# ScalarE writes the attention mask into the score banks, on a reordered first stage

**Trace summary.** One profiled execution on the slowest core, in us unless ns is written; L12 is line 12 of the kernel. 1 busy time (PEld: TensorE's weight loads), 2 busy tenths in 40 slices (PEclk: granted clock), 3 DMA queues, 4 the chain that ended last, 5 costly groups with the idle time before them and its releaser, 6 DMA issues.

```text
span 544.0 us, 13095 instructions; the slowest of 8 cores (539.1 to 544.0 us)
## 1 busy us (share of the span) xinstructions
PE 483.2 (89%) x4820; PEld 340.4 (63%) x4820; DVE 431.2 (79%) x678; ACT 334.3 (61%) x574; POOL 343.1 (63%) x408
## 2 busy tenths in 40 slices
PE   4798896888999999999999999999999999988875
PEld 2555453456767666676666666767666667675674
DVE  3777696978988888889888888899888988886613
ACT  3355543546667775777667766776577667854333
POOL 8200276976767886776877678677687767865101
PEclk9999997999999999999999999999999999998779
DMA  7600040020124041161320511313403110011010
GB/s 195 200 3 1 1 126 1 2 54 22 36 47 144 11 120 36 35 132 35 89 67 7 159 37 40 87 28 59 143 15 106 36 40 21 16 40 35 11 40 10
DMA packets 24862, 31.08 MB, mean 57 GB/s; under 512 B 4704, under 2 KB 15712, under 8 KB 24800
## 3 DMA queue, kind: packets, MB, share of 16 engines
q1 hardware_dynamic: 24032, 29.53, 21.2%
q10 hardware_dynamic: 768, 0.72, 0.5%
HBM read 18.18 MB, written 0.26 MB: 34 GB/s over the span
## 4 chain that ended last, share of the span: by engine, by line
POOL 32%; issue 29%; DVE 12%; PE 6%; ACT 4%; POOLq 0%; SPq 0%; DVEq 0%; DMA 0%; ACTq 0%
POOL area L1417 15%; POOL area L1431 7%; DVE area L1779 5%; DVE area L1760 3%; POOL area L1425 2%; PE quad L631 2%; POOL ff_rstd L1318 2%; ACT ff_xn L1176 1%; PE rest L677 1%; POOL newton_b L1388 1%; POOL newton_a L1386 1%; POOL rnorm L1392 1%; POOL ff_var L1439 1%; ACT guess L1095 1%; DVE row_sum L1819 1%
## 5 line engine op out<-in xcount | busy, mean ns | idle before, releaser
L1417 POOL TENSOR_TENSOR area<-area 128x1024 f32<-128x1024 f32 x48 | 113.6, 2366 | 42.3 <-DVE area L1779 40.6
L1425 POOL TENSOR_TENSOR area<-area,rnorm 128x1024 f32<-128x1024 f32 x48 | 91.4, 1903 | 3.3
L631 PE MATMUL quad<-w_qkv_sb,shifted 128*128 128x512 f32 x192 | 91.6, 601 | 0.5 <-DVE area L1779 0.5
L677 PEld LDWEIGHTS rest<-ident_f,area 128*128 128x128 f32 x384 | 44.5, 142 | 41.5 <-issue 30.0
L677 PE MATMUL rest<-ident_f,area 128*128 128x128 f32 x384 | 61.0, 282 | 8.5 <-DVE k_bd L1793 4.5
L1431 POOL TENSOR_TENSOR area<-area,row_inv 128x1024 f32<-128x1024 f32 x24 | 45.6, 1901 | 30.3 <-DVE row_inv L1824 30.3
L1745 DVE TENSOR_REDUCE sumsq<-area 128x16 f32<-128x1024 f32 x48 | 58.2, 1214 | 6.5 <-ACT area L1079 4.0
L739 PE MATMUL rest<-band,v_sb 128*64 128x128 f32 x768 | 60.4, 292 | 2.6 <-DMA band<-probs_t 2.6
L1079 ACT ACTIVATE area<-quad 128x1024 f32<-128x1024 f32 x48 | 49.2, 1025 | 18.3 <-PE quad L631 17.8
L1760 DVE TENSOR_TENSOR area<-quad,table 128x1024 f32<-128x1024 f32 x48 | 58.4, 1219 | 1.1 <-ACT area L1079 0.5
L1779 DVE TENSOR_TENSOR area<-quad,table 128x1024 f32<-128x1024 f32 x48 | 58.2, 1214 | 0.1
(11 more groups left out here) (143 smaller groups left out, 889.1 us busy)
## 6 DMA issues: line engine op xcount, KB each, us to landing
band<-probs_t SPq DMA_DIRECT2D x170, 64.0 KB, 2.0
w_qkv_sb<-in_w_qkv SPq DMA_DIRECT2D x18, 512.0 KB, 8.3
w_o_sb<-in_w_o SPq DMA_DIRECT2D x6, 512.0 KB, 6.7
w_sb<-in_w SPq DMA_DIRECT2D x6, 341.0 KB, 7.0
w_sb<-in_w SPq DMA_DIRECT2D x6, 192.0 KB, 6.6
scales_sb<-in_scales SPq DMA_DIRECT2D x6, 128.0 KB, 5.8
band<-probs_t ACTq DMA_DIRECT2D x10, 64.0 KB, 2.3
area<-in_qk_pad SPq DMA_DIRECT2D x1, 512.0 KB, 5.2
```

Of the source, the lines that this page charges most:

```text
L631: last = mm(unit_ps[side][:, i * CHUNK:(i + 1) * CHUNK], shifted[:, seq, tile * P:(tile + 1) * P], w_qkv_sb[:, layer % 2, at:at + CHUNK], ...
L677: last = mm(turn_ps[:, i * P:(i + 1) * P], rotated[:, u % 2, side, at:at + P], ident_f[:, :], start=True, stop=True, is_transpose=True)
L1417: tt(rotated[:, u % 2, side, :], rotated[:, u % 2, side, :], by_sin[:, side, :], ALU.add)\
L1425: tt(unit, unit, rnorm[:, side, :].unsqueeze(2).broadcast_to([P, HEADS, HEAD_DIM]), ALU.mult)\
```

**Old kernel.**

| what | value |
|---|---|
| time, median of 3 runs | 545.64 us |
| the profiled execution: its time | 545.83 us |
| the profiled execution: span of the slowest core | 544.0 us |
| TensorE busy (matmuls) | 483.2 us, 89% of the span |
| VectorE busy | 431.2 us, 79% |
| GpSimd busy | 343.1 us, 63% |
| ScalarE busy | 334.3 us, 61% |
| chain that ended last | GpSimd 32%, issue 29%, VectorE 12%, TensorE 6%, ScalarE 4% |

**Computes.**

```python
x = L0_attn_x                                  # (16, 256, 128)
x = x + _layernorm(_L0_attn_ref(_layernorm(x), ...))
x = x + _layernorm(_L0_ffn_ref(_layernorm(x), ...))

# inside _L0_ffn_ref, DEPTH = 6
x = attn_layer(shift_tokens(x), ...) + x
x = ffn_layer(shift_tokens(x), ...) + x

# local_attention, WINDOW = 32: a window sees itself and the one before
mask = (it < jb) | (it > jb + w) | (jb == -1)
sim = jnp.einsum('bhwie,bhwje->bhwij', bq, bk2) * QK_SCALE
sim = jnp.where(mask, -jnp.finfo(sim.dtype).max, sim)
attn = jax.nn.softmax(sim, -1)
out = jnp.einsum('bhwij,bhwje->bhwie', attn, bv2)
```

**Change tried.** The mask is written into both score banks by one ScalarE instruction per unit (`seed_scores`, from a mask table in float32 that has all 128 rows), for units 1 to 23; unit 0 keeps the matmuls. The score matmuls add to what was written. In `mix`, the first pair of each bank opens the accumulation and the other pairs follow without opening it. In stage A the loop over slots becomes a written-out order on TensorE, ScalarE and VectorE, the load of `qk_pad` is split in two, and dummy matmuls move. In the main stage the order within a step changes on ScalarE (`take_v`), GpSimd (`make_next_table`) and VectorE (`ff_scale` ahead of both row maxima, sines and cosines swapped, the upper half ahead of the lower), and the first steps are reordered on all engines. Dummy matmuls are added in the last units.

```diff
 TensorE, scores
-                if half == 0:
-                    if u >= 2:
-                        pe.wait_ge(att_ready, u - 1)
-                    else:
-                        if u > 0:
-                            pe.wait_ge(lowered[0], u)
-                            pe.wait_ge(lowered[1], u)
-                if u == 0 and half == 0:
-                    pe.wait_ge(mask_ready, MASK_STEPS)
-                mm(wide_ps[:, half * CHUNK:(half + 1) * CHUNK], spread_b[0:2 * WINDOW, :],
-                   mask_b[0:2 * WINDOW, 0 if tile == 0 else 1, :, :].rearrange("p h j -> p (h j)"),
-                   start=True, stop=False, skip_group_check=True)
+                if u == 0:
+                    if half == 0:
+                        pe.wait_ge(mask_ready, MASK_STEPS)
+                    mm(wide_ps[:, half * CHUNK:(half + 1) * CHUNK], spread_b[0:2 * WINDOW, :],
+                       mask_b[0:2 * WINDOW, :, :].rearrange("p h j -> p (h j)"),
+                       start=True, stop=False, skip_group_check=True)
+                else:
+                    pe.wait_ge(seeded, u)
 TensorE, mix
-                                  band[:, u % 2, 0:TILE_WINDOWS, probs_of], start=True, stop=tile == 0,
+                                  band[:, u % 2, 0:TILE_WINDOWS, probs_of],
+                                  start=pair % CHUNK_PAIRS == 0, stop=tile == 0,
 ScalarE
+            def seed_scores(u):
+                layer, tile, seq = place_of(u)
+                if u == 1:
+                    act.wait_ge(lowered[0], u)
+                    act.wait_ge(lowered[1], u)
+                else:
+                    act.wait_ge(att_ready, u - 1)
+                at = 2 * HEAD_DIM + P + (0 if tile == 0 else 1) * HEAD_DIM
+                av(wide_ps.rearrange("p (h j) -> p h j", h=HEADS),
+                   mask_f[:, at:at + HEAD_DIM].unsqueeze(1).broadcast_to([P, HEADS, HEAD_DIM]), ACT.Copy)\
+                    .then_inc(seeded, 1)
 ScalarE, unit_step
                 shift(step)
-                take_v(step - 1)
                 take_unit(step - 1, 1, 0)
                 square(step, 1)
+                take_v(step - 1)
...
                 exponentials(step - 1)
                 take_out(step - 2)
                 take_unit(step, 1, 1)
+                seed_scores(step)
 GpSimd, unit_step
                 scale_unit(step - 1, 0)
-                make_next_table(step)
                 rotate(step, 1)
...
                 rotate(step, 0)
+                make_next_table(step)
 VectorE, unit_step
                 turn_probs(step - 2)
+                sines(step, 1)
                 cosines(step, 1)
-                sines(step, 1)
                 add_output(step - 3)
                 sum_squares(step, 1)
                 ff_moments(step - 3)
                 sum_squares(step, 0)
+                ff_scale(step - 3)
+                row_maxima(step - 1, 1)
                 row_maxima(step - 1, 0)
-                ff_scale(step - 3)
+                lower(step - 1, 1)
                 lower(step - 1, 0)
-                row_maxima(step - 1, 1)
-                lower(step - 1, 1)
+                cosines(step, 0)
                 sines(step, 0)
-                cosines(step, 0)
 stage A, VectorE
-            def a_slot(i):
-                if i == 0:
-                    a_take_v(0)
-                elif i == 4:
-                    a_divide(0, 0)
-                a_maxima(i, 0)
-                if i >= 1:
-                    a_lower(i - 1)
-                a_maxima(i, 1)
-                a_cut_max(i)
-                a_split(i + 2)
-                if i == 2:
-                    a_take_v(1)
+            def a_items():
+                a_maxima(0, 0)
+                a_maxima(0, 1)
+                a_split(2)
+                a_cut_max(0)
+                a_maxima(1, 0)
+                a_lower(0)
+                a_maxima(1, 1)
+                a_take_v(0)
+                a_cut_max(1)
+                a_split(3)
...
 stage A, ScalarE
-            def a_slot(i):
-                if i >= 2:
-                    a_take_out(i - 2)
-                if i >= 1:
-                    a_exponentials(i - 1, 0)
-                a_upper_parts(i + 2)
-                if i >= 1:
-                    a_exponentials(i - 1, 1)
+            def a_items():
...
+                a_upper_parts(0)
+                a_upper_parts(1)
+                a_upper_parts(2)
+                a_upper_parts(3)
+                a_take_x(1)
+                a_exponentials(0, 0)
+                a_exponentials(0, 1)
+                a_upper_parts(4)
+                a_exponentials(1, 0)
+                a_take_out(0)
...
 TensorE, dummy matmuls at the ends
+                pe.wait_ge(zero_ready, 1)
+                keep_busy(a_mix_at, WARM_UPS)
+                if u == UNITS - 1 and side == 0 and half == 0:
+                    keep_busy(quad[:, 2 * CHUNK:3 * CHUNK], 12)
+                if u == UNITS - 2:
+                    keep_busy(turn_ps, 8)
-                    keep_busy(wide_ps, 12 if u == UNITS - 1 else 2)
+                    keep_busy(wide_ps, 13)
-                if u == UNITS - 1:
-                    keep_busy(wide_ps, 3)
+                if u >= UNITS - 2:
+                    keep_busy(wide_ps, 4)
+                elif u == UNITS - 3:
+                    keep_busy(turn_ps, 7)
```

More of the change, by code:

```diff
@@ L207, in build @@
         in_const, in_first, in_cols = sem("in_const"), sem("in_first"), sem("in_cols")
-        in_fold, in_values, in_ident = sem("in_fold"), sem("in_values"), sem("in_ident")
+        in_fold, in_down = [sem(f"in_fold{i}") for i in range(2)], sem("in_down")
+        in_values, in_ident = sem("in_values"), sem("in_ident")
         in_q, in_k, in_v, in_o, in_scales, in_w1, in_w2 = (
@@ L321, in _ @@
             load_x(0)
-            sp.dma_start(qk_pad_sb, qk_pad).then_inc(in_fold, 16)
+            for i in range(2):
+                at = slice(i * CHUNK, (i + 1) * CHUNK)
+                sp.dma_start(qk_pad_sb[:, at], qk_pad[:, at]).then_inc(in_fold[i], 16)
             sp.dma_start(v_block_sb, v_block).then_inc(in_values, 16)
@@ L480, in a_keys @@
                 to = a_keyed_at
-                if pair == 0:
+                if pair == 0 and i >= A_ITEMS - 3:
                     keep_busy(to, 4)
@@ L550, in turn_normed_seq @@
                 last.then_inc(seq_turned, 1)
-            def a_slot(i):
-                if i == 4:
-                    a_turn_out(0, 0)
-                a_scores(i)
-                if i >= 1:
-                    a_turn_max(i - 1)
-                if i >= 2:
-                    a_mix(i - 2, MIX_BANK_FREE[i - 2])
-                if i >= 1:
-                    a_keys(i - 1, 0)
-                a_project(i + 2)
-                if i >= 1:
-                    a_keys(i - 1, 1)
-                if i == 0:
[L567 to L571, removed]
+            def a_items():
+                a_turn_x(0)
+                a_project_v(0, (a_xt_sb, 1))
+                a_project(0)
+                a_project(1)
+                a_scores(0)
+                a_project(2)
+                a_scores(1)
+                a_turn_max(0)
+                a_project(3)
+                a_keys(0, 0)
+                a_turn_x(1)
+                a_scores(2)
+                a_turn_max(1)
+                a_keys(0, 1)
+                a_project(4)
+                a_keys(1, 0)
+                a_mix(0, (a_xt_sb, 2))
+                a_turn_max(2)
+                a_scores(3)
+                a_keys(1, 1)
+                a_project(5)
+                a_project_v(1, (a_o_sb, 1))
+                a_keys(2, 0)
+                a_scores(4)
+                a_turn_max(3)
+                a_mix(1, (a_v_sb, 2))
+                a_project(6)
+                a_keys(2, 1)
+                a_turn_out(0, 0)
+                a_scores(5)
+                a_keys(3, 0)
+                a_turn_max(4)
+                a_mix(2, (a_on_ready, 1))
+                a_keys(3, 1)
+                a_project(7)
+                a_scores(6)
+                a_keys(4, 0)
+                a_mix(3, (a_o_sb, 3))
+                a_turn_max(5)
+                a_keys(4, 1)
                 a_turn_out(0, 1)
-                a_scores(6)
-                a_turn_max(5)
+                a_scores(7)
                 a_turn_normed(0, (a_on_ready, 2))
@@ L591, in a_last_items @@
                 turn_normed_seq(0)
-            MIX_BANK_FREE = [(a_xt_sb, 2), (a_v_sb, 2), (a_on_ready, 1), (a_o_sb, 3)]
             a_fold_weights()
[L596 to L602, removed]
+            a_items()
             def project(u, side):
@@ L978, in a_upper_parts @@
             def a_upper_parts(i):
+                if i == 0:
+                    act.wait_ge(in_first, 16 * FIRST_LOADS)
                 act.wait_ge(a_qk_ps, i + 1)
@@ L1018, in take_normed_seq @@
                 av(stream[:, n, :], seq_at[n], ACT.Copy).then_inc(stream_ready, 1)
-            def a_slot(i):
-                if i >= 2:
```

(177 more changed lines are left out.)

35 lines of the change are left out of this document (18 added, 17 removed).

**After the run.** Change in run time: -0.6%.

The changed kernel takes 541.20 us against 544.15 us for the kernel before on the same chip: a ratio of 0.994, with a 95% interval of 0.9918 to 0.9963. It is faster by 0.6%, where 530 us was forecast. Two of its nine runs, at 574 and 577 us with four cores at a lower granted clock, are left out of the ratio.

What follows compares the result with a forecast made beforehand. The prediction took TensorE to be nearest its limit in the main stage, with VectorE next. From 545.6 us it took 9 (main stage), 5 (stage A) and 2 (ends), giving 529.6, say 530 us, range 517 to 542.

Steps and rivals of the forecast that it cites:

- the largest: Main stage: units 1 to 23 were to gain 9 us, about half of at most 18 us of mask matmuls.
- The step that failed was the first: Main stage: TensorE, busy 327 of 350 us, is nearest its limit, so removing mask matmuls (at most 18 us) counts.
- could grow: Main stage, TensorE between ff_turn and ff_turn_back: waits for ff_xs (2.9 us) and ff_xn (5.2 us) might eat the gain.
- The second failed step: Main stage, ScalarE: the write costs about 1.01 us and fits, as about 30% of the stage is free.
- The forecast's own way to the other side: Main stage: the write ahead of shift delays the next projection 1.01 us in 23 units; about 562 us, slower 0.07.
- The third: Main stage, VectorE: ff_scale runs ahead of a row maximum, and the 8.9 us wait for turned keys can shrink.
- Stage A: Stage A: upper parts issued earlier cut VectorE's waits ahead of a_split (5.9 us) and reciprocals (3.9 us), returning about 5 us.
- The other half of the reasoning: Stage A, VectorE: the 3.9 us wait ahead of the reciprocals was counted toward the return of about 5 us.
- The ends: Both ends of the kernel, with dummy matmuls added: a gain put at 2 us.

**Why the prediction was wrong.**

The forecast was 530 us, and the kernel takes 541.2: three gains were added (9 us in the main stage, 5 in stage A, 2 at the ends), and the largest had the wrong sign. The main cause of the measured outcome: the main stage's step went from 17.91 to 18.17 us, because the write of the mask stands in a gapless run of ScalarE ahead of shift (its copy of the next unit's shifted tokens), on which TensorE's next projection waits. Eighteen steps at +0.26 us lose 4.7 us, about what is gained up to unit 2 (4.4 us), so that little more than the gain at the end is left. With the write moved one place, behind shift, the step is 17.97 us and the kernel takes 537.74 us; with no mask at all it is the same 17.97 us. Putting the mask matmuls back in place of the write does not restore the old step: on the new order it is then 18.15 us, and the kernel takes 538.86 us.

The step that failed was the first: that TensorE, busy for 327 of 350 us, is nearest its limit and that taking work off it counts, by about half of the 18 us of mask matmuls. On the order of the kernel before, leaving the mask matmuls out with nothing in their place gave a step of 17.90 us against 17.91, and a ratio of 1.0018 (0.9997 to 1.0038). TensorE's time was not on the path there: from 150 to 470 us it was busy for 10.4 us less, and its waits grew by as much, the one for ff_xs (VectorE's scaled input of the feed-forward, behind the scores) from 5.8 to 12.6 us and a new one of 3.5 us for ScalarE's copy of the turned queries. What does set the step is read from chains of waits, and no run takes a link out of the old one. In the kernel before, the chain from 300 to 350 us has no piece on TensorE; its largest named part is GpSimd's rotation (24.5%), and 35.5% of it is time for which the profile shows no wait. In the changed kernel the short step's chain has ScalarE's run from ff_xn (the feed-forward's input, turned back) to shift in it.

The forecast named the wait for ff_xs as something that "could grow" and then still booked half the gain, with no measurement behind the half. The Trainium skill, "Perfetto Trace Analysis", in "Identifying the Most-Contended Engine", says that TensorE's matmul busy share is no good measure of how close a kernel is to the limit, that its share of peak throughput and the busy share of its weight loads serve instead, and that the most-contended engine is to be optimized first. The first part agrees with this case: with TensorE busy for 327 of 350 us, taking the mask matmuls away changed the step by 0.01 us. The last does not lead to the path here: by busy shares VectorE would come first (301 of 350 us before the change, against 235 of TensorE's weight loads), and the short step's chain after it runs for 8.0 us without a break through ScalarE, the least busy of the four engines before the change (244 of 350 us).

The second failed step was that ScalarE has 30% of the stage free, and that the write is therefore free. The duration was right (1.01 us forecast, 1.01 measured). But the free time lies elsewhere in the step, where ScalarE waits for GpSimd's sums of squares (33.9 us in 18 steps of the changed kernel) and for the projection (24.1 us); between ff_xn and the end of shift it has none. Put into the kernel before in place of the mask matmuls, with no reorder, the write lengthened the short step by 0.68 us and the long one by 0.01 (mean 17.91 to 18.24 us), and the kernel took 556.14 us against 543.90. The forecast's own way to the other side, that the write delays shift and with it the next projection, is what happened. Its size was off: it charged 1.01 us to each of 23 units, and only every second step pays, and not the whole 1.01.

The third was that running ff_scale (which makes ff_xs) ahead of a row maximum would help, and that VectorE's shorter wait for turned keys would shorten the step. That wait did shrink, from 8.9 to 6.3 us between 250 and 400 us, but the step did not: with no mask on either side it is 17.90 us on the old order and 17.97 on the new. The new order also makes the mask matmuls cost: with them it has a step of 18.15 us, 0.18 more than without, as VectorE's row maxima then start 0.2 us later, behind the second half of the scores. So the 0.26 us of the step (17.91 to 17.97 to 18.17) are 0.06 for the order with the matmuls gone and 0.20 for the write on it. No run has the write behind shift on the old order; an estimate from the two kernels with no mask (17.90 and 17.97 us) is that it could save 0.07 us a step more at most.

Stage A came out near its size: about 5 us forecast, 4.4 us measured up to unit 2 on the slowest cores and 5.4 us as a mean of all eight. VectorE's wait there for the upper parts that ScalarE takes out fell as forecast, from 7.9 to 4.2 us over its eight items. The other half of the reasoning, the wait ahead of the reciprocals, stayed (3.9 and 4.3 us). No run changes stage A alone, so that the shorter wait made the gain is read from the trace and not shown.

The ends were put at 2 us, with no measurement behind the figure. The last stretch alone gave 4.9 us on the slowest core and 3.2 us as a mean of the eight: from 500 to 520 us the mean granted clock of TensorE was 0.76 of full speed (2.4 GHz) before and 1.00 after, with 50 more matmuls in the stretch, the dummy ones among them. That the dummy matmuls did this was not tried by itself; all kernels with the new orders and dummies share the short end, whatever writes the mask.

The chances, 0.83 for faster by over 1%, were too sure for a sum whose largest term came from a busy share and not from a wait that ends last.

Of the change in mix, that it opens the accumulation once a bank, nothing is seen in the time: its matmuls of 128 columns take 283 ns before and 286 ns after, in 150 to 500 us. It belongs to the write: the Trainium skill, "PSUM — Partial Sum Buffer", in "The four PSUM rules", says that writes by ScalarE leave TensorE's accumulation bits as they are, and that a matmul which opens an accumulation clears those of its whole bank, in the groups of 32 partitions that it writes. No run here shows what a mix that opens every pair would leave for the write.

**What to carry to other kernels.**

Before work is taken off the busiest engine, look at what it waits for next: if a wait follows behind the removed work, the time goes into that wait. Leaving the work out altogether, without a replacement, is a cheap run that gives the most its removal can bring on that order of the engines; here it would have said 0 on the old order, and 0.18 us a step on the new one. When work is moved to an engine with free time, find where in its order the free time lies, and place the work behind the result that others wait for: one place in ScalarE's order was worth 0.2 us in each of 18 steps.

**What was not expected of the hardware.**

The mean step of units 2 to 20 is the same on all eight cores to 0.02 us, in the kernel before (17.90 to 17.92 us) and after (18.16 to 18.18 us), so that a change of 0.1 us in it can be read from one profile, where the times of the kernel before spread over 3.8 us (542.83 to 546.60). ScalarE's write of 128x1024 into the two banks takes 1012 ns, the copy of the same size out of them 1006 ns. Each of the two table loads in a step takes 1.28 us, and they are part of the unbroken run: 2.56 of its 8.0 us. The Trainium skill, "ScalarE: Activation LUTs", in "What ACT_TABLE_LOAD costs", gives about 1283 ns for the load, which agrees, and about 1380 ns of drain with it; here the next activation begins 0.01 us behind the load, and the load 0.02 us behind the activation before it, so the measurement decides: no such drain adds to the run.
